# A third w2 buffer, another PSUM home for the Q projection, and attention products issued one block later, in a transformer layer on eight cores

**Trace summary.** The page is one execution under the profiler, slowest core; times in us unless marked ns, Lnnn a source line. Parts: engine busy times, 40 slices in busy tenths (PEclk is TensorE's granted clock), DMA queues, the critical chain, the costliest instruction groups (busy, mean ns, idle before and its releaser), DMA issues.

```text
span 4382.5 us, 39708 instructions; the slowest of 8 cores (4294.4 to 4382.5 us)
## 1 busy us (share of the span) xinstructions
PE 3359.1 (77%) x13863; PEld 1418.0 (32%) x14108; DVE 840.1 (19%) x1355; ACT 732.3 (17%) x882; POOL 292.4 (7%) x556
## 2 busy tenths in 40 slices
PE   3888847767767776776567999987755699998777
PEld 2554512222212222222243444432223344443222
DVE  2333341111111112111122222220002222222000
ACT  1111124323333432330000101100000011010000
POOL 0000000000000000000001111111000111111110
PEclk9777759988888988898868999998886799999888
DMA  4221212212212221114605666645551476764555
GB/s 81 39 39 29 39 30 61 62 44 60 62 51 52 60 62 44 54 57 122 169 14 105 121 119 122 119 87 100 99 114 31 82 125 115 126 120 87 98 102 93
DMA packets 166527, 350.14 MB, mean 80 GB/s; under 512 B 19259, under 2 KB 99396, under 8 KB 162500
## 3 DMA queue, kind: packets, MB, share of 16 engines
q0 software_dynamic: 79488, 246.45, 33.2%
q1 hardware_dynamic: 86852, 101.15, 7.5%
HBM read 577.17 MB, written 16.78 MB: 136 GB/s over the span
## 4 chain that ended last, share of the span: by engine, by line
PE 64%; DMA 16%; DVE 10%; issue 5%; ACT 4%; SPq 0%; DVEq 0%; ACTq 0%; POOL 0%; POOLq 0%
PE pq L978 9%; PE pq L989 9%; DMA wd_w2s<-w_h 8%; PE pq L1132 7%; PE pq L469 3%; PE pq L373 3%; DMA wc_mk<-masks_h 3%; PE pq L382 3%; PE pq L601 2%; PE pq L593 2%; DMA wc_xoc<-xo_oc 2%; PE pq L590 2%; PE pq L598 2%; PE pq L559 2%; PE pq L549 1%
## 5 line engine op out<-in xcount | busy, mean ns | idle before, releaser
L1132 PE MATMUL pq<-dp_x2s,wd_w2s 128*128 128x512 bf16 x1756 | 480.5, 435 | 203.5 <-DMA wd_w2s<-w_h 197.1
L978 PE MATMUL pq<-wd_xln,wd_w 128*128 128x512 bf16 x1756 | 406.0, 382 | 44.2 <-DMA wd_b<-b_h 39.7
L989 PE MATMUL pq<-wd_xln,wd_w 128*128 128x512 bf16 x1752 | 402.0, 379 | 2.1
L1132 PEld LDWEIGHTS pq<-dp_x2s,wd_w2s 128*128 128x128 bf16 x1792 | 189.7, 109 | 492.8 <-issue 354.2
L574 ACT ACTIVATE wc_p<-pq,gl_sml 128x1024 bf16<-128x1024 f32 x256 | 285.0, 1113 | 204.2 <-PE pq L555 204.2
L978 PEld LDWEIGHTS pq<-wd_xln,wd_w 128*128 128x128 bf16 x1792 | 176.1, 98 | 257.2 <-issue 49.0
L989 PEld LDWEIGHTS pq<-wd_xln,wd_w 128*128 128x128 bf16 x1792 | 175.3, 98 | 211.4
L1030 ACT ACTIVATE dp_s<-pq 128x512 bf16<-128x512 f32 x112 | 66.9, 597 | 1028.2 <-PE pq L1023 1006.1
L1057 DVE TENSOR_TENSOR dp_x<-dp_s,pq 128x512 bf16<-128x512 bf16 x112 | 77.1, 689 | 831.2 <-PE pq L1049 815.5
L613 DVE RECIPROCAL wc_recA<-pq 1x512 f32<-1x512 f32 x16 | 53.5, 3346 | 874.8 <-PE pq L601 874.8
L578 ACT ACTIVATE wc_p<-pq,gl_sml 128x512 bf16<-128x512 f32 x256 | 175.9, 687 | 215.2 <-PE pq L562 210.9
(11 more groups left out here) (180 smaller groups left out, 3441.7 us busy)
## 6 DMA issues: line engine op xcount, KB each, us to landing
wd_w<-w_h POOLq DMA_DIRECT2D x224, 512.0 KB, 7.0
wc_mk<-masks_h SPq DMA_DIRECT2D x512, 128.0 KB, 2.1
wd_w2s<-w_h POOLq DMA_DIRECT2D x128, 448.0 KB, 5.2
wa_xb<-x_tiles POOLq DMA_DIRECT2D x16, 1024.0 KB, 10.2
wd_b<-b_h POOLq DMA_DIRECT2D x112, 128.0 KB, 6.6
wc_wq<-wq_h POOLq DMA_DIRECT2D x16, 512.0 KB, 6.1
wc_xoc<-xo_oc SPq DMA_DIRECT2D x16, 512.0 KB, 7.2
wc_wo<-wo_h POOLq DMA_DIRECT2D x16, 512.0 KB, 7.5
```

Source lines behind the costliest of these rows:

```text
L978: x1ms = [(lambda hc, bx1=bx1, w=lw13: (lambda e: e.matmul(bx1[:, 0:TD], w(hc, 0), xln2[:, hc * TD:(hc + 1) * TD], start=(hc == 0), stop=F ...
L989: x3ms = [(lambda hc, bx3=bx3, w=lw13: (lambda e: e.matmul(bx3[:, 0:TD], w(hc, 1), xln2[:, hc * TD:(hc + 1) * TD], start=(hc == 0), stop=F ...
L1132: return lambda e: e.matmul(pb[hc % 2][:, 0:TD], w2s[idx % 2][:, jj * 128:(jj + 1) * 128], x2s[:, fc2 * TD:(fc2 + 1) * TD], start=(q == 0 ...
```

**Starting point.**

| what | before |
|---|---|
| median of three runs | 4387.94 us (4376.67 to 4399.23) |
| profiled execution, its own time | 4384.17 us |
| span of its slowest core (core 6) | 4382.5 us |
| spans of the eight cores | 4294.4 to 4382.5 us |
| TensorE matmul busy | 3359.1 us, 77% |
| VectorE, ScalarE, GpSimd busy | 840.1, 732.3, 292.4 us |
| mean granted TensorE clock, eight cores | 0.856 to 0.873 |

**Task.**

```python
x = x + attn(_layernorm(x))
    # q = x@wq+bq ; k = x@wk+bk ; v = x@wv+bv ; weights = softmax(mask(q@k.T * scale)) ; (weights@v)@wo + bo
x = x + ffn(_layernorm(x))
    # probs = softmax(x@Wg.T) ; rw, sel = top_k(probs, 2) ; rw normalised
    # for each of the two experts e:
    #   x1 = x@W1.T + lora1(e) ; x3 = x@W3.T + lora3(e)
    #   x2 = silu(x1) * x3
    #   out += (x2@W2.T + lora2(e)) * rw
```

**Modification.** There are three parts. The down projection's weight tile `w2s` gets three buffers in place of two, with a third semaphore, so that the load of group i waits for the matmuls of group i-3. The Q projection accumulates in `pq[0]` (banks 0 and 1) in place of banks 6 and 7, and waits for the previous head's last exponential; the wait for the previous head's final product (`evac_prev`) moves to the first value product of a head, which is what next writes banks 6 and 7. Within a head, the row sums and value products of block sx-2, not sx-1, are issued after the scores of block sx. One more wait (`vrB_prev`) covers banks 4 and 5.

```diff
-        w2s = [WD.al(f'w2s_{i}', [128, 14 * 128], BF16) for i in range(2)]
+        w2s = [WD.al(f'w2s_{i}', [128, 14 * 128], BF16) for i in range(3)]
...
-                            pb[6 + half][:, 0:512],
+                            pq[0][:, half * 512:(half + 1) * 512],
                             wq_sb[h % 2][:, hc * 128:(hc + 1) * 128],
                             xlnown[:, hc * TOWN + half * 512: hc * TOWN + (half + 1) * 512],
...
             if h == 0:
-                wts += [('ve', a_ve), ('sc', a_sc)]
+                wts += [('ve', a_ve), ('sc', a_sc), ('ve', kb_done)]
             else:
-                wts += [('ve', evac_prev)]
+                wts += [('sc', exp31_prev)]
             pe_q = P.g('tensor', qms, waits=wts, inc='pe')
...
-                    pb[6 + half][:, 0:512],
+                    pq[0][:, half * 512:(half + 1) * 512],
                     bq_sb[:, h:h + 1], SCALE, op0=ALU.add, op1=ALU.mult)))(half)
...
-            ], waits=[('sc', qsq)], inc='pe')
+            ], waits=[('sc', qsq)] + ([('ve', vrB_prev)] if vrB_prev else []), inc='pe')
...
-                lav_s[sx] = P.g('tensor', lav, waits=[('sc', exp_s[sx])], inc='pe')
+                wts = [('sc', exp_s[sx])]
+                if sx == 0:
+                    wts.append(('ve', evac_prev))
+                lav_s[sx] = P.g('tensor', lav, waits=wts, inc='pe')
 
             for sx in range(32):
                 emit_sc(sx)
-                if sx >= 1:
-                    emit_lav(sx - 1)
+                if sx >= 2:
+                    emit_lav(sx - 2)
+            emit_lav(30)
             emit_lav(31)
...
+            vrB_prev = vr
...
-                    if idx >= 2:
-                        P.wait('gpsimd', 'pe', qgrp_pe[idx - 2])
+                    if idx >= 3:
+                        P.wait('gpsimd', 'pe', qgrp_pe[idx - 3])
...
-                    w2dma = P.dma('gpsimd', w2s[idx % 2], w2_h[hc, q], sem=f'dW{idx % 2}')
+                    w2dma = P.dma('gpsimd', w2s[idx % 3], w2_h[hc, q], sem=('dW0', 'dW1', 'dW2')[idx % 3])
...
-                                pb[hc % 2][:, 0:TD], w2s[idx % 2][:, jj * 128:(jj + 1) * 128],
+                                pb[hc % 2][:, 0:TD], w2s[idx % 3][:, jj * 128:(jj + 1) * 128],
...
-                    wts = [(f'dW{idx % 2}', w2dma), ('ve', x2ve[NFC - 1])]
+                    wts = [(('dW0', 'dW1', 'dW2')[idx % 3], w2dma), ('ve', x2ve[NFC - 1])]
```

More of the change, by code:

```diff
@@ L224, in build_program @@
         semnames = ['pe', 'sc', 've', 'dCon', 'dWkv', 'dX0', 'dX1', 'dM0',
-                    'dM1', 'dQ0', 'dQ1', 'dO0', 'dO1', 'dXoc0', 'dXoc1', 'dSt0', 'dSt1',
+                    'dM1', 'dQ0', 'dQ1', 'dO0', 'dO1', 'dXoc0', 'dXoc1', 'dSt0', 'dSt1', 'dW2',
                     'dXr', 'dF0', 'dF1', 'dB0', 'dB1', 'dB2', 'dA0', 'dA1',
@@ L458, in build_program @@
         evac_prev = None
+        vrB_prev = None
         for h in range(NH):
```

**Predicted.** The prediction took the down projection's wait for w2 loads as the costliest wait touched. Savings of 195 + 45 + 15 - 5 = 250 us led from 4388 to 4138 us; it predicted 4140 us, range 4065 to 4240.

**Effect.** The edit saved 6.1% of the run time.

The changed kernel took 4143.41 us (median) against 4396.61 us for the kernel before: a ratio of 0.9393, 95% interval 0.9354 to 0.9432. In some executions, of each of these kernels, the cores of one half of the chip or of both run at a lower clock and the time is some per cent longer: the medians count these executions, the ratios and intervals leave them out. The prediction was 4140 us in a range of 4065 to 4240.

A forecast was written before the change was run, and what follows sets the result against it.

The forecast's parts named there:

- The main cause: Down projection: with two buffers a w2 load landing after 5.2 us hides behind one 3.18 us group; TensorE waited 197.1 us.
- that term: Down projection stage with a third w2 buffer: 486 us in place of 684, about 195 us saved, some through faster matmuls.
- The reason for the remainder: Down projection: 3.8 us a group, since at 3.2 us the loads would want nearly all the DMA engines' time.
- The strongest way to end slower: Two w2 loads share a limit, landing in about 10 us; product order adds 3 us per head: about 4395 us; slower 0.02.
- 15 waits of 3 us on the division: Attention: the Q projection no longer waits for the division, which saves 45.1 us.
- a faster start of the matmuls: Attention: starting without a pause lets the Q projection's first matmuls run faster, perhaps 15 us more saved.
- The later products: Attention: they attack only 7.3 us of waits for an exponential; counted as nothing, or minus 5 us.
- the mask wait: Attention: a head's third scores need their mask before the first products run; the existing 48.5 us of mask waits stay.
- The sum: Whole change: 195 + 45 + 15 - 5 = 250 us saved, from 4388 to 4138 us.

**Why the prediction was right, and where its terms were off.**

**The main cause.** The down projection's matmuls waited for their weights, because a load could only start when the matmuls two groups earlier were done, so its 5.2 us from issue to landing had one group of 3.2 us to hide behind. A third buffer gives it two groups. Alone, with nothing else changed, this buffer brought the kernel to 0.9518 of its time (0.9408 to 0.9627), where the whole change gave 0.9393 (0.9354 to 0.9432). On one and the same core the wait for these loads went from 197 to 68 us, and the two down projections from 339 and 345 us to 239 and 232.

**The size of that term.** I had put the stage at 486 us in place of 684, about 195 us saved (the two differ by 198); the mean of the eight cores went from 674.5 to 474.9 us, 200 us saved. In that mean the idle time fell by 133 us; the other 67 us are in the matmuls themselves, whose busy time fell from 474.6 to 407.9 us. On the core read above it went from 493.7 to 407.3 us, while the granted clock of the two stretches went from 0.87 and 0.83 to 0.99 and 0.98. A row before shows how the two hang together: after a wait of 2.25 us 15 matmuls took 5.08 us, where 14 take 3.18 us at full speed. The Trainium skill describes on its page "TensorE: Matmul & The Clock Gate", under "HAM oscillation — how this bites in real kernels", a kernel in which the wait for a load after each short group of matmuls sends the array back to its lower clock every time. This trace agrees in part: behind the wait of 2.25 us the matmuls started slowly, behind one of 1.24 us 14 took the full-speed 3.18 us.

**The reason for the remainder was wrong.** The prediction gave a group 3.8 us and not 3.2, because at 3.2 us the loads would want nearly all of the DMA engines' time. The figure was near (476 / 128 = 3.7 us), and the DMA engines did become 94% busy once a fourth buffer was added, but they kept up: with four buffers the waits fell to 20 us, all but 0.9 us of it for the first load of each half, and the first half took 203.6 us where the same core had needed 226.3 us with three. With three buffers it is still the landing that is not quite hidden: 6.4 us in the median, up to 10.6 us, behind two groups of 3.1 us. Sharing has this part in it: with two loads in flight a landing takes 6.4 us in place of 5.4, and two groups are 6.3. I held the same wrong reason after the result, and only the fourth buffer showed it. The strongest way to end slower, that two loads in flight only share a limit already reached and land in 10 us (4395 us in the prediction, 4391 by its own terms), failed at the same point: they landed in 6.4 us, and the engines moved 141 GB/s in place of 95 to 97.

**The Q projection.** The prediction counted 45 us for 15 waits of 3 us on the division, and 15 us for a faster start of the matmuls. Moved alone, with two w2 buffers and the old order of the products, the ratio was 0.9901 (0.9861 to 0.9941): the stretch from the first Q projection to the first output projection fell from 1367.5 to 1318.5 us in the mean, of which 4.1 us is only a wait that now stands ahead of the first Q projection. So 45 us were right and the 15 us were not there: on one core the Q matmuls were busy 147.3 us before, 148.6 with the move and 144.0 with the whole change. They follow the broadcast of the reciprocals without a pause and yet start at the pace of the lower clock.

**The later products.** The prediction counted nothing, or a loss of 5 us. Added to the Q projection's move they lengthened the stretch from 1318.5 to 1326.0 us; alone, from 1367.5 to 1370.0 us, where the kernel with the third buffer alone, its attention unchanged, had 1368.2. So the loss has the sign foreseen. The wait foreseen is there too: the third scores of a head now stand ahead of the first products, and their mask isn't there yet. In the timeline of the kernel after (start, duration, [idle, releaser]), the second block's last matmul and the third's first:

```profile
862.09 0.63 PE L556 MATMUL pq<-wc_q,pp_K 128*128 128x512 bf16 x1
863.81 0.58 PE L550 MATMUL pq<-wc_q,pp_K 128*128 128x512 bf16 x1 [1.08 <-DMA wc_mk<-masks_h]
```

That wait comes about once a head, 17.7 us in all on this core. But the net loss is not idle time: in the mean of the eight cores, with the Q projection moved, 16.3 us of waits came before the scores of the first half, and 11.4 us went before the row sums and 4.3 us before the scores of the second half. From the first Q projection to the first output projection TensorE stood still for 316.1 us without the later products and 317.0 us with them, and its matmuls were busy 1002.4 and 1009.0 us, 1.9 to 11.7 us more on each core. (Without the move: 361.4 and 360.3 us still, 1006.1 and 1009.8 us busy; the execution with unchanged attention had 358.2 and 1010.0, so these differences are no clearer than the spread.) The step of the prediction that the mask wait is what costs time is thus not borne out; why the matmuls take longer, and why the loss is 7.5 us with the Q projection moved and 2.5 us without, stays open.

**The sum.** Forecast: 195 + 45 + 15 - 5 = 250 us. Measured, in means of the eight cores: 200 us in the down projection and 37 us in attention (1367.5 - 1326.0 - 4.1), 237 us: the 5 us too few in the first make up for less than a third of the 18 us too many in the second. The means of the eight spans differ by 254 us (4331.5 and 4077.7), and the other 17 us are no work of the change. They lie ahead of the first Q projection, which began at 604.6 us in the mean before and at 592.1 after, although its new wait put it back by 4.1 us: on cores 4 to 7 the K matmuls, which the change leaves alone, were busy 129.0 to 142.8 us before and 120.0 to 120.7 after. That the total came so near to the forecast is in part luck.

**What to carry to other kernels.**

For a stream of weight loads, set the landing time from issue beside the time of one group of matmuls: the buffers in flight must cover it, with the spread of the landing times and not only their median (here 5.2 us against 3.2 us asked for a third buffer, and 6.4 us with peaks of 10 us for a fourth). The Trainium skill, on its page "Trainium Kernel Development and Optimization" under "Best Practices", names double buffering as the way to overlap loads with compute; in this trace two buffers left 197 us of waits, so the number has to be read from the rows. And a busy share of the DMA engines under such a wait tells what the buffers allow, not what the engines can move.

**What the runs showed of the hardware that was not expected.**

The DMA engines of a core served the loads of four buffers at 94% busy and 161 GB/s with 0.9 us of waits behind the first load of each half; at 56% and 95 to 97 GB/s, with two buffers, TensorE had waited 197 us. Nor does such a busy share fix the rate: in the 17 us behind the last matmul, with other transfers, the same engines moved 242 GB/s at 93% busy. Their load made a single transfer only moderately slower: 5.2 to 5.4 us from issue to landing with two buffers, 6.4 with three, 6.7 and 7.5 with four.

Matmuls right ahead did not yet bring the higher clock. In the kernel after, TensorE waits 7.15 us for the reciprocals; then their broadcast on one partition fills the 3.7 us up to the Q projection, whose first weight loads still come 0.43 us apart, the pace of 1.2 GHz, before 23 follow in 4.87 us, 0.21 us each, the pace of 2.4 GHz. Whether matmuls on all partitions would have raised it was not tried. The timeline of core 3:

```profile
839.81 2.04 PE L625 MATMUL pq<-wc_recA,gl_orf 1*128 1x512 f32 x2 [7.15 <-DVE wc_recB L621]
...
841.65 1.91 PE L627 MATMUL pq<-wc_recB,gl_orf 1*128 1x512 f32 x2
...
843.49 8.75 PE L470 MATMUL pq<-pp_xlnown,wc_wq 128*128 128x512 bf16 x32
...
846.03 0.15 PEld L470 LDWEIGHTS pq<-pp_xlnown,wc_wq 128*128 128x128 bf16 x1 [0.28 <-issue]
...
846.46 0.15 PEld L470 LDWEIGHTS pq<-pp_xlnown,wc_wq 128*128 128x128 bf16 x1 [0.28 <-issue]
...
846.88 4.87 PEld L470 LDWEIGHTS pq<-pp_xlnown,wc_wq 128*128 128x128 bf16 x23 [0.28 <-issue]
```
